# Feed-forward in three column chunks of 512, 512 and 384 instead of four of 352, with one bank each, and stationary halves and weights at one address remainder by 256 bytes

## The chip, the cores and the metric

The kernel runs on one core of one Trainium2 chip. The metric is the device time of one execution in microseconds (us). Three runs of the kernel before gave 1170.64, 1170.78 and 1171.21 us, so the median is 1170.78 us. Five engines work beside each other on the core: TensorE (PE: matmuls; PEld: its loads of the stationary operand), VectorE (DVE), ScalarE (ACT), GpSimd (POOL) and SyncE (SP, which here issues every DMA).

## What is computed

The input x has 2 x 2048 rows of 512 numbers, the context 2 x 77 rows of 512. First comes a cross-attention with 16 heads and a causal mask, then a feed-forward part in which every linear layer works on numbers rounded, in blocks of 16, to the eight sizes of FP4.

```python
x = x + xattn(layernorm(x), ctx, ctx, Wq, bq, Wk, bk, Wv, bv, Wo, bo)
h = layernorm(x)
gate = fp4_linear(h, w_gate)          # 512 -> 1408
y    = fp4_linear(h, w_up)            # 512 -> 1408
x = x + fp4_linear(silu(gate) * y, w_down)   # 1408 -> 512

def fp4_linear(x, w):                 # both operands rounded, the sum in fp32
    return einsum('bsk,nk->bsn', fp4_quant_dequant(x), fp4_quant_dequant(w))

def fp4_quant_dequant(x):             # blocks of 16 along the last dimension
    scale = maximum(max(abs(block)) / 6, 1e-12)
    return nearest_of([0, .5, 1, 1.5, 2, 3, 4, 6])(abs(block / scale)) * sign * scale
```

## The kernel before, in words

The 4096 rows are 32 tiles of 128 rows (t = 0 to 31). The program has two phases. The attention phase goes over the 32 tiles, one per turn, rounds the feed-forward weights in its gaps, and stores x after attention in DRAM (`x_dram`). The feed-forward phase goes over the 32 tiles again; its first four and last two turns are written out, the ones between are a hardware loop (`run`, L1275).

Every product is made of three matmuls (`split_matmuls`, L172): the operands are split into a high and a low half, and high x high, high x low and low x high are summed in one PSUM bank. L177, L178 and L179 are these three. A sum over 512 rows of the weight has four blocks of 128, so one chunk of columns costs 12 matmuls.

In turn a of the feed-forward phase TensorE does, in this order: `gate(a, c)` and `up(a, c)` for the chunks c of 352 of the 1408 columns (four chunks, 96 matmuls of 352 columns, into `g_ps` and `u_ps`, which have two banks each, used in turns); between them `scales_transposed(a-1)` (L1403), one transpose of the 120 block scales; and then `down(a-2)` (L1423), 33 matmuls of 512 columns into `d_ps`. The stationary operand is a block of the activation halves (`xnh`, `xnl` for gate and up; `hqh`, `hql` for down), the moving one the weights (`wguh`, `wgul`; `wd`). In the attention phase the query projection has `xnh`, `xnl` against `wqh`, `wql` in 12 matmuls of 512 columns, and the output projection `ath`, `atl` against `woh`, `wol` likewise.

ScalarE takes silu of a chunk of `g_ps` into `silu` (L1485), VectorE multiplies it with the chunk of `u_ps` into `hid` (L1583). A bank may be written again when the chunk two places earlier has been taken, so `gate` waits for `silu_ready` and `up` for `hid_ready` of chunk c-2. Then, one turn later, VectorE rounds `hid` to FP4 with per-block scales (`block_max` L121, `block_scale`, `invert`, `negate`, `divide`, `make_magic`, `add_magic`, `grid` L1586). The rounded values are transposed by a DMA (`hgt`). Their scales go over TensorE (L1410), ScalarE (`scale_rows`, L1511) and DRAM (`st_dram`, L1320) and come back spread over 16 partitions per block row (`scale_wide`), by eight DMAs of 16 partitions for x (L1333) and eight for h (L1340). VectorE multiplies the two (`hq_full` L1594, `x_full` L1627), and ScalarE and VectorE split the product in halves (`hq_high`, `hq_low`; `x_high`, `x_low`). The order on each engine is the order in which `iteration(a)` of that engine's part is written.

The first two gate chunks and the first up chunk of tile 0 are computed within the last turns of the attention (`first_gate`, `first_up`). Tile 1's halves lie in `hqh` and `hql`, over memory of the attention, so they wait until all of the attention's stores have landed (`attention_over`, L1283). The last tile is rounded in two parts of columns (`FIRST_PART`, `LAST_PART`) and transposed by TensorE (`last_transposed`, L1412).

Where tiles lie in the partition, as the address's remainder by 256 bytes (read from the built program of each):

| tiles | before | changed |
|---|---|---|
| xnh, xnl (stationary of gate, up, query) | 0, 0 | 128, 128 |
| wguh, wgul, start of the gate or up chunks | 128, 0, 128, 0 | 128, 128, 128 |
| wqh, wql (moving of the query projection) | 224, 224 | 128, 128 |
| ath, atl / woh, wol | 224 / 224 | 128 / 128 |
| hqh, hql / wd | 192 / 192 | 64 / 64 |

Of the kernel before, what the change touches and what calls it, by code (L numbers as in the profile page):

```python
# [16 lines left out]
P = 128  # L17
# [48 lines left out]
GU_N = 352  # L66
GU = FF // GU_N
# [139 lines left out]
class Shared:  # L207


    def __init__(self, ctx, nc):  # L210
# [9 lines left out]
        self.xn = sb("xn", [P, E])  # L220
        self.xnh, self.xnl = sb("xnh", [P, EC, P], F32R), sb("xnl", [P, EC, P], F32R)
# [123 lines left out]
def attention(nc, keep, k, f, x, ctx_in, Wq, bq, Wk, bk, Wv, bv, Wo, bo, w_gate, w_up, w_down, x1_dram, wd_dram, ws_dram):  # L345

    with ExitStack() as ctx:
# [9 lines left out]
        vext = sb("vext", [CTX, B, 2, HALF_HEADS, VW])  # L357
        wqh, wql = sb("wqh", [P, EC, E], F32R), sb("wql", [P, EC, E], F32R)
# [829 lines left out]
def feed_forward(nc, keep, k, f, over, x1_dram, wd_dram, st_dram, out):  # L1188

    with ExitStack() as ctx:  # L1190
# [3 lines left out]
        silu = sb("silu", [P, 2, GU_N])  # L1194
# [36 lines left out]

        FIRST_PART, LAST_PART = Part(None, 2 * GU_N), Part(2 * GU_N, None)

# [55 lines left out]

        def first_gate(pe, c):  # L1290
# [6 lines left out]
            cols = slice(c * GU_N, (c + 1) * GU_N)  # L1297
            split_matmuls(pe, g_ps[:, c, 0:GU_N], [
# [3 lines left out]
        def first_up(pe):  # L1302
            cols = slice(FF, FF + GU_N)
            split_matmuls(pe, u_ps[:, 0, 0:GU_N], [
                (xqh[:, d, :], xql[:, d, :], k.wguh[:, d, cols], k.wgul[:, d, cols]) for d in range(EC)
            ]).then_inc(up_done, 1)

        def sp_part(sp):
# [6 lines left out]
            def scales_out(t):  # L1315
                sp.wait_ge(rows_ready, t + 1)
                if reached(t):
                    sp.wait_ge(x_wide_loaded, 16 * (P // BLK) * t)
                    sp.wait_ge(wide_loaded, 16 * (P // BLK) * t)
# [8 lines left out]
            def x_scales_in(t):  # L1328
# [7 lines left out]
            def scales_in(t):  # L1336
                if reached(t):
                    sp.wait_ge(hqf_ready, t)
                for b in range(P // BLK):
                    sp.dma_start(scale_wide[b * BLK:(b + 1) * BLK, 0:FC, :].rearrange("p c k -> p (c k)"),  # L1340
                                 st_dram[b:b + 1, 0:FC * P].to_broadcast([BLK, FC * P])).then_inc(wide_loaded, 16)
# [12 lines left out]
            for a in range(T + 3):  # L1354
# [4 lines left out]
                if looped(a - 1):  # L1359
                    scales_out(a - 1)  # L1360
                    x_scales_in(a - 1)
# [19 lines left out]
        def pe_part(pe):  # L1381
            def gate(t, c):
# [4 lines left out]
                cols = slice(c * GU_N, (c + 1) * GU_N)  # L1387
                if reached(GU * t + c - 1):
                    pe.wait_ge(silu_ready, GU * t + c - 1)
                split_matmuls(pe, g_ps[:, c % 2, 0:GU_N], [  # L1390
# [3 lines left out]
            def up(t, c):  # L1394
                high, low = halves_of(t)
                cols = slice(FF + c * GU_N, FF + (c + 1) * GU_N)
                if reached(GU * t + c - 1):
                    pe.wait_ge(hid_ready, GU * t + c - 1)
                split_matmuls(pe, u_ps[:, c % 2, 0:GU_N], [
# [3 lines left out]
            def scales_transposed(t):  # L1403
# [3 lines left out]
                else:  # L1407
                    pe.wait_ge(first_cols_ready, 1)
                    pe.wait_ge(over.att_ready, 2 * T)
                pe.transpose(hq_ps[0:SB, 0, 0, :], scale_cols[:], ident[:]).then_inc(rows_done, 1)  # L1410

            def last_transposed(g):  # L1412
                pe.wait_ge(last_ready, 1 if g == 0 else 2)
                if g < 2:
                    pe.wait_ge(rows_ready, END)
                else:
                    pe.wait_ge(lastl_ready, g - 1)
                c0, c1 = HQ_GROUPS[g]
                for c in range(c0, c1):
                    transposed = pe.transpose(hq_ps[:, g % 2, c - c0, :], hquant.z[:, c * P:(c + 1) * P], ident[:])  # L1420
# [27 lines left out]
            def iteration(a):  # L1448
                if valid(a) and reached(a):
# [338 lines left out]
```

## Time and profile before

| | |
|---|---|
| median of 3 runs | 1170.78 us |
| the profiled execution: its own time | 1172.72 us |
| the profiled execution: span, first to last instruction | 1170.9 us |
| attention phase | about 0 to 434 us |
| feed-forward phase | about 434 to 1171 us |
| PE busy | 1151.4 us |
| DVE busy | 970.1 us |
| ACT busy | 482.4 us |
| POOL busy | 180.0 us |
| mean granted TensorE clock | 1.000 |

The page counts an engine as busy while at least one of its instructions runs. Matmuls overlap in the array, so a busy PE is not yet a PE at its peak: how fast it goes is read from the distance between the starts of two matmuls in a row, not from the duration shown for one. A row of the timeline has the start in us from the span's start, the duration in us, the engine, the line of the kernel, the operation, output<-inputs and the shape, and in brackets how long the engine was idle before it and who ended that.

### The profile page before, as it was taken

What the parts mean: (1) busy time and instruction counts of PE and PEld (TensorE: products, weight loads), DVE (VectorE), ACT (ScalarE), POOL (GpSimd) and SP (SyncE); (2) the same over time, 40 slices, a digit from 0 to 9 for tenths busy, and PEclk for the clock granted to TensorE, in tenths of its full rate; (3) what the DMA queues carried; (4) which work ended last, traced back from release to release, by engine and by line L of the source; (5) the groups of instructions that cost most, each with busy time, mean ns of one, the idle gap of its engine ahead of it and who ended that gap; (6) DMA issues with size and microseconds to landing.
All of it is one profiled execution on the core that took longest, in us unless ns stands there. A gap on an engine that the chain in (4) does not pass through costs nothing.

```text
span 1170.9 us, 21792 instructions
## 1 busy us (share of the span) xinstructions
PE 1151.4 (98%) x6916; PEld 1042.8 (89%) x6916; DVE 970.1 (83%) x1609; ACT 482.4 (41%) x1201; POOL 180.0 (15%) x305
## 2 busy tenths in 40 slices
PE   7899999999999989999999999999999999999998
PEld 6688888888888889999999999999999999999997
DVE  6778888888888877898888888888888888888865
ACT  3556656565666642333322333333333223323321
POOL 2433333333333310100000000000000000000000
PEclk9999999999999999999999999999999999999999
DMA  7133332333445327563454335444533554453352
GB/s 241 35 101 105 92 105 91 104 100 101 141 132 156 120 87 226 118 115 70 94 98 90 88 82 102 81 90 95 96 79 88 99 87 88 87 106 71 84 84 45
DMA packets 139473, 119.26 MB, mean 102 GB/s; under 512 B 91637, under 2 KB 102981, under 8 KB 139180
## 3 DMA queue, kind: packets, MB, share of 16 engines
q1 hardware_dynamic: 139436, 118.83, 43.2%
q8 instruction: 16, 0.26, 0.1%
q14 instruction: 21, 0.17, 0.1%
HBM read 74.47 MB, written 24.94 MB: 85 GB/s over the span
## 4 chain that ended last, share of the span: by engine, by line
PE 91%; DVE 4%; ACT 2%; issue 1%; DMA 1%; POOL 0%; SPq 0%; DVEq 0%; ACTq 0%; POOLq 0%
PE g_ps L177 7%; PE u_ps L177 7%; PE g_ps L178 7%; PE u_ps L178 7%; PE u_ps L179 7%; PE g_ps L179 7%; PE d_ps L1443 6%; PE d_ps L1444 6%; PE d_ps L1442 6%; PE o_ps L792 6%; PE s_ps L730 3%; PE s_ps L772 2%; PE w_ps L177 2%; PE q_ps L178 2%; PE q_ps L179 2%; PE q_ps L177 2%
## 5 line engine op out<-in xcount | busy, mean ns | idle before, releaser
L177 PE MATMUL g_ps<-wguh,xnh 128*128 128x352 f32 x496 | 162.4, 327 | 0.5 <-issue 0.5
L177 PE MATMUL u_ps<-wguh,xnh 128*128 128x352 f32 x496 | 159.9, 322 | 0.4 <-DVE hid L1583 0.4
L178 PE MATMUL u_ps<-wgul,xnh 128*128 128x352 f32 x496 | 159.8, 322 | 0.0
L178 PE MATMUL g_ps<-wgul,xnh 128*128 128x352 f32 x496 | 159.8, 322 | 0.0
L179 PE MATMUL u_ps<-wguh,xnl 128*128 128x352 f32 x496 | 159.6, 322 | 0.0
L179 PE MATMUL g_ps<-wguh,xnl 128*128 128x352 f32 x496 | 159.5, 322 | 0.0
L905 ACT ACTIVATE probs<-s_ps,nsmax 128x77 f32<-128x77 f32 x512 | 114.1, 374 | 88.1 <-DVE nsmax L997 88.1
L1583 DVE TENSOR_TENSOR hid<-u_ps,silu 128x352 f32<-128x352 f32 x128 | 66.9, 523 | 77.7 <-PE u_ps L179 75.5
L1444 PE MATMUL d_ps<-wd,hql 128*128 128x512 f32 x330 | 128.9, 391 | 0.0
L1443 PE MATMUL d_ps<-wd,hqh 128*128 128x512 f32 x330 | 128.9, 391 | 0.0
L1442 PE MATMUL d_ps<-wd,hqh 128*128 128x512 f32 x330 | 128.4, 389 | 0.0
L1485 ACT ACTIVATE silu<-g_ps 128x352 f32<-128x352 f32 x128 | 58.6, 461 | 133.5 <-PE g_ps L179 133.5
L276 POOL TENSOR_TENSOR nmean<-f_mv,minus_one 128x1 f32<-128x1 f32 x32 | 6.1, 192 | 637.7 <-DVE f_mv L271 637.7
L148 ACT ACTIVATE quant_magic<-quant_z 128x512 bf16<-128x512 f32 x65 | 41.1, 633 | 132.1 <-DVE quant_z L142 79.5
L177 PEld LDWEIGHTS g_ps<-wguh,xnh 128*128 128x128 f32 x496 | 93.1, 188 | 2.6 <-issue 0.9
L178 PEld LDWEIGHTS g_ps<-wgul,xnh 128*128 128x128 f32 x496 | 93.3, 188 | 1.1
L177 PEld LDWEIGHTS u_ps<-wguh,xnh 128*128 128x128 f32 x496 | 93.1, 188 | 0.8 <-DVE hid L1583 0.7
L179 PEld LDWEIGHTS u_ps<-wguh,xnl 128*128 128x128 f32 x496 | 93.4, 188 | 0.0
L179 PEld LDWEIGHTS g_ps<-wguh,xnl 128*128 128x128 f32 x496 | 93.4, 188 | 0.0
L178 PEld LDWEIGHTS u_ps<-wgul,xnh 128*128 128x128 f32 x496 | 93.2, 188 | 0.0
L792 PEld LDWEIGHTS o_ps<-vbd,probsT 128*128 128x128 f32 (+1 forms) x640 | 73.9, 191 | 5.1 <-issue 5.0
L792 PE MATMUL o_ps<-vbd,probsT 128*128 128x66 f32 (+2 forms) x640 | 78.2, 277 | 0.0
(177 smaller groups left out, 2524.6 us busy)
## 6 DMA issues: line engine op xcount, KB each, us to landing
scale_wide<-st_dram SPq DMA_DIRECT2D x248, 88.0 KB, 3.4
xin<-in_x_dram SPq DMA_DIRECT2D x32, 256.0 KB, 2.7
x_dram<-x SPq DMA_DIRECT2D x32, 256.0 KB, 2.2
xin<-x_dram SPq DMA_DIRECT2D x32, 256.0 KB, 2.7
out_dram<-y SPq DMA_DIRECT2D x32, 256.0 KB, 2.0
scale_wide<-st_dram SPq DMA_DIRECT2D x248, 32.0 KB, 1.8
w_wide<-ws_dram SPq DMA_DIRECT2D x30, 256.0 KB
wd_dram<-wd_out SPq DMA_DIRECT2D x11, 512.0 KB, 3.5
```

The costliest lines, as they stand in the source:

```text
L148: s.activation(self.magic[:, part.cols], self.z[:, part.cols], ACT.Copy, scale=ULP_SHIFT).then_inc(self.shifted_ready, 1)
L177: pe.matmul(out, lh, rh, start=(i == 0), stop=False)
L178: pe.matmul(out, lh, rl, start=False, stop=False)
L179: last = pe.matmul(out, ll, rh, start=False, stop=(i == n - 1))
L730: last = pe.transpose(s_ps[0:rows, i // 4, (i % 4) * P:(i % 4 + 1) * P], probs[:, at:at + rows], ident[:])
L792: last = pe.matmul(o_ps[:, half, h0 * VW:(h1 + 1) * VW], probsT[0:rows, i, :], vbd[0:rows, b, half, c, 0:(h1 - h0 + 1) * VW], start=(c == ...
L905: last = act.activation(probs[:, h * CTX:(h + 1) * CTX], s_ps[:, bank, i * CTX:(i + 1) * CTX], ACT.Exp, bias=nsmax[:, at:at + 1], scale=1.0)
L1442: pe.matmul(total, high[:, c, :], wd[:, 0, c, :], start=(c == 0), stop=False)
L1443: pe.matmul(total, high[:, c, :], wd[:, 1, c, :], start=False, stop=False)
L1444: summed = pe.matmul(total, low[:, c, :], wd[:, 0, c, :], start=False, stop=(c == FC - 1))
L1485: act.activation(silu[:, c % 2, :], g_ps[:, c % 2, 0:GU_N], ACT.Silu).then_inc(silu_ready, 1)
L1583: dve.tensor_tensor(hid[:, c * GU_N:(c + 1) * GU_N], u_ps[:, c % 2, 0:GU_N], silu[:, c % 2, :], ALU.mult).then_inc(hid_ready, 1)
```

## The change

The column chunks become 512, 512 and 384 wide, so gate and up of one tile have 72 matmuls, not 96. `g_ps` and `u_ps` have three banks each, one per chunk; `hq_ps` is gone, and the transposed scales go to `xn_ps`, those of the last tile to `g_ps`. A bank is taken again one tile later, and its wait names the chunk of the tile before. silu is written straight into `hid`, and waits for the division of the tile before (`z_ready`), which reads `hid`; the product is written in place. The two sets of eight spreading DMAs become one DMA each of 128 partitions. The transpose of the scales moves to the place between `gate(a, 0)` and `up(a, 0)` from turn 3 on, and behind `up(a, 0)` in turns 1 and 2. VectorE's and ScalarE's orders are rewritten for three chunks. Two unused tiles of 128 and 32 bytes per partition shift what is allocated behind them. The first part of the last tile is 1024 columns, not 704.

```diff
-GU_N = 352
-GU = FF // GU_N
+GU_COLS = [(0, 512), (512, 1024), (1024, FF)]
+GU = len(GU_COLS)
...
+        sb("ahead_of_xnh", [P, 32])
         self.xnh, self.xnl = sb("xnh", [P, EC, P], F32R), sb("xnl", [P, EC, P], F32R)
...
+        sb("ahead_of_wqh", [P, 8])
         wqh, wql = sb("wqh", [P, EC, E], F32R), sb("wql", [P, EC, E], F32R)
...
-        silu = sb("silu", [P, 2, GU_N])
...
-        g_ps = ps("g_ps", [P, 2, 512])
-        u_ps = ps("u_ps", [P, 2, 512])
-        hq_ps = ps("hq_ps", [P, 2, 4, P])
+        g_ps = ps("g_ps", [P, GU, 512])
+        u_ps = ps("u_ps", [P, GU, 512])
...
             def x_scales_in(t):
...
-                for b in range(P // BLK):
-                    sp.dma_start(scale_wide[b * BLK:(b + 1) * BLK, FC:SC, :].rearrange("p c k -> p (c k)"),
-                                 st_dram[b:b + 1, FC * P:SC * P].to_broadcast([BLK, EC * P])).then_inc(x_wide_loaded, 16)
+                sp.dma_start(scale_wide[:, FC:SC, :].rearrange("p c k -> p (c k)"),
+                             st_dram[:, FC * P:SC * P].unsqueeze(1).to_broadcast([P // BLK, BLK, EC * P])).then_inc(x_wide_loaded, 16)
...
             def up(t, c):
                 high, low = halves_of(t)
-                cols = slice(FF + c * GU_N, FF + (c + 1) * GU_N)
-                if reached(GU * t + c - 1):
-                    pe.wait_ge(hid_ready, GU * t + c - 1)
+                total, cols = up_of(c)
+                if reached(t):
+                    pe.wait_ge(hid_ready, GU * (t - 1) + c + 1)
+                else:
+                    pe.wait_ge(over.att_ready, 2 * T)
...
-                if reached(GU * t + c - 1):
-                    act.wait_ge(hid_ready, GU * t + c - 1)
-                act.activation(silu[:, c % 2, :], g_ps[:, c % 2, 0:GU_N], ACT.Silu).then_inc(silu_ready, 1)
+                if reached(t):
+                    act.wait_ge(hquant.z_ready, t)
+                total, cols = gate_of(c)
+                act.activation(hid[:, cols], total, ACT.Silu).then_inc(silu_ready, 1)
...
             def divide_last(part, done):
+                hquant.block_max(dve, hid[:], part)
                 hquant.block_scale(dve, done, part=part)
```

On TensorE, in the loop over the tiles, around the transpose of the scales, before:

```order
L179 MATMUL u_ps<-wguh,xnl 128x352
L1406 REGISTER_ALU [waits cols_ready]
L1410 MATMUL hq_ps<-ident,scale_cols 120x128 [waits rows_ready]
L177 MATMUL g_ps<-wguh,xnh 128x352 [waits silu_ready]
L178 MATMUL g_ps<-wgul,xnh 128x352
L179 MATMUL g_ps<-wguh,xnl 128x352
```

and in the changed kernel:

```order
L179 MATMUL g_ps<-wguh,xnl 128x512
L1423 MATMUL xn_ps<-ident,scale_cols 120x128 [waits rows_ready,cols_ready]
L177 MATMUL u_ps<-wguh,xnh 128x512 [waits hid_ready]
L178 MATMUL u_ps<-wgul,xnh 128x512
L179 MATMUL u_ps<-wguh,xnl 128x512
```

The transpose has moved ahead of the first up chunk, every gate and up matmul is wider, and the chunk behind it waits for `hid_ready` of the tile before.

On VectorE, in the second half of one turn of the loop, before (`quant_` tiles belong to the rounding of x two tiles ahead, `hql` to the low halves for the down product):

```order
L142 TENSOR_TENSOR quant_z<-xn,quant_ninv 128x512 [waits quant_ninv_ready]
L1601 TENSOR_TENSOR hql<-hqf,hqh 128x1408 [waits hqh_ready]
L1581 REGISTER_ALU
L1583 TENSOR_TENSOR hid<-u_ps,silu 128x352 [waits up_done,silu_ready]
L153 TENSOR_SCALAR quant_magic<-quant_magic 128x512 [waits quant_shifted_ready]
L157 SCALAR_TENSOR_TENSOR quant_z<-quant_magic,quant_z 128x512 [waits quant_magic_ready]
L1628 REGISTER_ALU
L1629 REGISTER_ALU [waits xgt_loaded]
L1630 TENSOR_TENSOR w_q<-xgt,scale_wide 128x512 [waits x_wide_loaded]
L310 SCALAR_TENSOR_TENSOR quant_magic<-quant_magic,quant_z 128x512 [waits quant_sum_ready]
L1581 REGISTER_ALU
L1583 TENSOR_TENSOR hid<-u_ps,silu 128x352 [waits up_done,silu_ready]
```

and in the changed kernel:

```order
L142 TENSOR_TENSOR quant_z<-xn,quant_ninv 128x512 [waits quant_ninv_ready]
L153 TENSOR_SCALAR quant_magic<-quant_magic 128x512 [waits quant_shifted_ready]
L157 SCALAR_TENSOR_TENSOR quant_z<-quant_magic,quant_z 128x512 [waits quant_magic_ready]
L1593 REGISTER_ALU
L1596 TENSOR_TENSOR hid<-u_ps,hid 128x512 [waits up_done,silu_ready]
L311 SCALAR_TENSOR_TENSOR quant_magic<-quant_magic,quant_z 128x512 [waits quant_sum_ready]
L1641 REGISTER_ALU
L1643 TENSOR_TENSOR w_q<-xgt,scale_wide 128x512 [waits x_wide_loaded,xgt_loaded]
L1593 REGISTER_ALU
L1596 TENSOR_TENSOR hid<-u_ps,hid 128x384 [waits up_done,silu_ready]
```

The low halves `hql` are made earlier in the changed turn, the rounding of x goes on without a product between its steps, and the last product of the turn stands alone behind `x_full`. `xnl` is made in the next turn, behind the block maximum of `hid`.

On SyncE, the DMAs of one turn, before (numbers stand for partitions x elements):

```order
L1313 DMA out_dram<-y 128x512 [waits y_stored,y_ready]
L264 DMA xin<-x_dram 128x512 [waits f_x1_loaded]
L1320 DMA st_dram<-scale_rows 120x128 [waits wide_loaded,x_wide_loaded,rows_ready]
L1333 DMA scale_wide<-st_dram 16x512 [waits xf_ready,rows_stored]
L1333 DMA scale_wide<-st_dram 16x512 x7
L1340 DMA scale_wide<-st_dram 16x1408 [waits hqf_ready]
L1340 DMA scale_wide<-st_dram 16x1408 x7
L1326 DMA_TRANSPOSE hgt<-hg 128x11x128 [waits hqf_ready,hquant_grid_ready]
L1351 DMA_TRANSPOSE xgt<-quant_magic 128x4x128 [waits xf_ready,quant_grid_ready]
```

and in the changed kernel:

```order
L1324 DMA out_dram<-y 128x512 [waits y_stored,y_ready]
L265 DMA xin<-x_dram 128x512 [waits f_x1_loaded]
L1331 DMA st_dram<-scale_rows 120x128 [waits wide_loaded,x_wide_loaded,rows_ready]
L1343 DMA scale_wide<-st_dram 128x1x512 [waits xf_ready,rows_stored]
L1350 DMA scale_wide<-st_dram 128x1x1408 [waits hqf_ready,rows_stored]
L1337 DMA_TRANSPOSE hgt<-hg 128x11x128 [waits hqf_ready,hquant_grid_ready]
L1361 DMA_TRANSPOSE xgt<-quant_magic 128x4x128 [waits xf_ready,quant_grid_ready]
```

Sixteen spreading DMAs have become two.

## Rows read from the trace of the kernel before

**Rows 1.** The page: busy time and share of the span per engine; the chain's shares

```profile
PE 1151.4 (98%) x6916; PEld 1042.8 (89%) x6916; DVE 970.1 (83%) x1609; ACT 482.4 (41%) x1201; POOL 180.0 (15%) x305
...
PE 91%; DVE 4%; ACT 2%; issue 1%; DMA 1%; POOL 0%; SPq 0%; DVEq 0%; ACTq 0%; POOLq 0%
```

**Rows 2.** Waits: engine, line, waited for: us in total, times, longest us

```profile
ACT silu L1485 <- PE g_ps L179: 133.5, 88, 3.4
...
DVE hid L1583 <- PE u_ps L179: 75.5, 86, 2.7
```

**Rows 3.** Timeline of PE over one tile of the loop: firsts of chunks

```profile
806.50 0.32 PE L177 MATMUL g_ps<-wguh,xnh 128*128 128x352 f32 x1
...
808.40 0.32 PE L177 MATMUL u_ps<-wguh,xnh 128*128 128x352 f32 x1
...
810.31 0.27 PE L1410 MATMUL hq_ps<-ident,scale_cols 128*120 128x128 f32 x1
810.33 0.41 PE L177 MATMUL g_ps<-wguh,xnh 128*128 128x352 f32 x1
...
812.35 0.32 PE L177 MATMUL u_ps<-wguh,xnh 128*128 128x352 f32 x1
...
814.28 0.32 PE L177 MATMUL g_ps<-wguh,xnh 128*128 128x352 f32 x1
...
818.08 0.33 PE L177 MATMUL g_ps<-wguh,xnh 128*128 128x352 f32 x1
...
821.93 0.39 PE L1442 MATMUL d_ps<-wd,hqh 128*128 128x512 f32 x1
...
829.45 0.32 PE L177 MATMUL g_ps<-wguh,xnh 128*128 128x352 f32 x1
```

**Rows 4.** Timeline of PE, query projection: the third matmul and the twelfth

```profile
403.35 0.40 PE L179 MATMUL q_ps<-wqh,xnl 128*128 128x512 f32 x1
...
405.45 0.39 PE L179 MATMUL q_ps<-wqh,xnl 128*128 128x512 f32 x1
```

**Rows 5.** Busy time in the tile of rows 3; then VectorE at its end

```profile
806.50:829.45 22.95, 22.95 (x132) 21.60 (x130) 19.33 (x28) 7.20 (x12) 1.08 (x4) 1.00 0.47 90
...
843.70 0.69 DVE L310 SCALAR_TENSOR_TENSOR quant_magic<-quant_magic,quant_z 128x512 bf16<-128x512 bf16 x1
845.14 0.53 DVE L1583 TENSOR_TENSOR hid<-u_ps,silu 128x352 f32<-128x352 f32 x1 [0.76 <-PE u_ps L179]
```

**Rows 6.** Issues (KB each, us to landing); timeline: a spreading DMA of 128 partitions

```profile
st_dram<-scale_rows SPq DMA_DIRECT2D x31, 60.0 KB, 1.6
...
407.70 0.62 SPq L499 DMA_DIRECT2D w_wide<-ws_dram  x1
...
411.54 1.18 POOL L587 TENSOR_TENSOR w_q<-grid_t,w_wide 128x512 f32<-128x512 bf16 x1 [6.73 <-DMA w_wide<-ws_dram]
```

**Rows 7.** Timeline: from the end of the attention to turn 3

```profile
434.35 0.32 PE L177 MATMUL u_ps<-wguh,xnh 128*128 128x352 f32 x1
435.79 0.32 SPq L465 DMA_DIRECT2D x_dram<-x  x1
439.61 0.27 ACT L1504 ACTIVATE scale_cols<-quant_scale 128x32 f32<-128x32 f32 x1 [4.10 <-DMA x_dram<-x]
...
447.31 1.62 DVE L122 TENSOR_REDUCE hquant_amax<-hid 128x88 f32<-128x1408 f32 x1
449.62 0.32 PE L1410 MATMUL hq_ps<-ident,scale_cols 128*120 128x128 f32 x1 [0.77 <-ACT scale_cols L1493]
...
461.39 0.40 PE L177 MATMUL g_ps<-wguh,xnh 128*128 128x352 f32 x1
...
485.34 0.32 PE L177 MATMUL g_ps<-wguh,xnh 128*128 128x352 f32 x1
```

**Rows 8.** Timeline of PE at the end: behind the third-last down product

```profile
1150.71 0.60 PE L1420 MATMUL hq_ps<-ident,hquant_z 128*128 128x128 f32 x4
1151.49 0.47 PE L1442 MATMUL u_ps<-wd,wguh 128*128 128x512 f32 x1 [0.18 <-DVE wgul L1601]
```

More of the change, by code:

```diff
@@ L1448, in iteration @@
             def iteration(a):
+                early = isinstance(a, int) and a < 3
                 if valid(a) and reached(a):
                     gate(a, 0)
+                if looped(a - 1) and not early:
+                    scales_transposed(a - 1)
+                if valid(a) and reached(a):
                     up(a, 0)
-                third = isinstance(a, int) and a == 2
-                if looped(a - 1) and not third:
+                if looped(a - 1) and early:
                     scales_transposed(a - 1)
@@ L1464, in iteration @@
                     up(a, 2)
-                    gate(a, 3)
-                    up(a, 3)
                 if valid(a - 2):
@@ L1551, in iteration @@
                     hq_high(a - 2)
+                if x is not None and reached(a):
+                    f.centre(act, x)
                 if valid(a):
@@ L1557, in iteration @@
                 if x is not None:
-                    f.centre(act, x)
+                    if not reached(a):
+                        f.centre(act, x)
                     act.wait_ge(xgt_loaded, 16 * (x - 2))
@@ L1582, in gate_times_up @@
                 dve.wait_ge(up_done, GU * t + c + 1)
-                dve.tensor_tensor(hid[:, c * GU_N:(c + 1) * GU_N], u_ps[:, c % 2, 0:GU_N], silu[:, c % 2, :],
-                                  ALU.mult).then_inc(hid_ready, 1)
+                lo, hi = GU_COLS[c]
+                dve.tensor_tensor(hid[:, lo:hi], up_of(c)[0], hid[:, lo:hi], ALU.mult).then_inc(hid_ready, 1)
             def grid(t):
@@ L1645, in iteration @@
                 h, x = looped(a - 1), rounded(a)
-                second, third = (isinstance(a, int) and a == one for one in (1, 2))
+                first, second = (isinstance(a, int) and a == one for one in (0, 1))
                 done = a
@@ L1649, in iteration @@
                     hquant.block_max(dve, hid[:])
+                if direct(a) and not (isinstance(a, int) and a == 2):
+                    x_low(a)
+                if h:
                     if reached(a - 1):
@@ L1665, in iteration @@
                     hquant.add_magic(dve, done)
+                    grid(a - 1)
+                if x is not None and not first:
+                    f.norm_stats(dve, x)
                 if valid(a) and not second:
                     gate_times_up(a, 0)
-                if h:
-                    grid(a - 1)
-                if x is not None:
+                if first:
                     f.norm_stats(dve, x)
-                if valid(a):
                     gate_times_up(a, 1)
-                if not reached(a):
                     first_low()
-                if third:
+                if second:
+                    gate_times_up(a, 1)
+                if looped(a - 2):
                     hq_low(a - 2)
@@ L1685, in iteration @@
                     f.divide(dve, x)
-                if looped(a - 2) and not third:
-                    hq_low(a - 2)
-                if valid(a):
-                    gate_times_up(a, 2)
-                if x is not None:
                     xquant.make_magic(dve, PIECES + x + 1)
                     xquant.add_magic(dve, PIECES + x + 1)
+                if valid(a) and not first and not second:
+                    gate_times_up(a, 1)
+                if x is not None:
+                    f.grid(dve, x)
                 if direct(a + 1):
                     x_full(a + 1)
-                if x is not None:
-                    f.grid(dve, x)
                 if second:
@@ L1701, in iteration @@
                     dve.wait_ge(cols_ready, END)
-                    hquant.block_max(dve, hid[:], FIRST_PART)
                     divide_last(FIRST_PART, T)
+                    hq_full(END - 1)
                     round_last(FIRST_PART, T)
-                    hq_full(END - 1)
                 if valid(a):
-                    gate_times_up(a, 3)
-                if direct(a + 1) and not second:
-                    x_low(a + 1)
-                if valid(a):
+                    gate_times_up(a, 2)
                     dve.wait_ge(hid_ready, GU * (a + 1))
             run(dve, iteration)
-            hquant.block_max(dve, hid[:], LAST_PART)
             hq_low(END - 1)
```

75 lines of the change are left out of this document (39 added, 36 removed).

## The prediction

> **What bounds the kernel now.** I read the busy times first: PE is busy for 98% of the span, VectorE for 83%, and the chain that ended last lies on PE for 91% [rows 1]. The waits say the same from the other side: the longest ones of the feed-forward phase are ScalarE and VectorE waiting for a gate or up chunk [rows 2]. Nothing large waits the other way. So I read the distance between the starts of matmuls in the timeline [rows 3]. One tile takes 829.45 - 806.50 = 22.95 us: gate and up take 821.93 - 806.50 = 15.43, the down product 829.45 - 821.93 = 7.52. PE doesn't wait in it, so a tile costs what its matmuls cost, and the question is what a matmul of 512 or 384 columns costs beside one of 352.
>
> Chunk 0 (remainder 128 against 0) takes 1.90 us for 12 matmuls, or 158.3 ns each. Chunk 3 (0 against 0) takes 3.85 us for 24, or 160.4 ns. Of the 33 down matmuls (512 columns, 192 against 192) one takes 227.9 ns. From 352 to 512 columns at one remainder that is 67.5 ns for 160 columns, 0.422 ns a column, which leaves a part of some 12 ns that does not depend on the width. That part is paid per matmul. The transpose of the scales costs the rest: 812.35 - 810.31 = 2.04 us for it and a chunk, some 0.11 more than the chunk alone.
>
> The query projection is the one place with 512 columns at differing remainders (0 against 224). Nine steps take 405.45 - 403.35 = 2.10 us, 233.3 ns each [rows 4]: 5.4 ns more than a down matmul.
>
> The Trainium skill (TensorE: Matmul & The Clock Gate, Back-to-back issue gap) gives the distance as N / 2.4 + 2.5 ns, with no word on addresses. The rows disagree: 227.9 ns, where it gives 215.8, at a granted clock of 1.00. By the page's fixed part an estimate of the saving is 24 x 2.5 ns a tile, 2 us in all.
>
> **The change, part by part.** (1) Wider chunks. Before, gate and up take 15.43 us a tile. After, 48 matmuls of 512 columns at one remainder cost 48 x 227.9 ns = 10.94 us, and 24 of 384 cost 24 x (160.4 + 32 x 0.422 = 173.9 ns) = 4.17 us; with the transpose's 0.11 that is 15.22 us. A tile saves 0.21 us and takes 22.74. The gain is small since the columns stay the same and only 24 fixed parts go, and of those some is given back: chunks 0 and 2 have been cheaper than the others. The trace has no 512-column matmul at 128 against 128, so it is bounded. From below: the fixed part of chunk 0, 2.1 ns less, 225.8 ns, which saves 0.10 more a tile. From above: the query's 233.3 ns, which costs 0.26 more, and then nothing is left. I take the down value, as both sides there have one remainder. For the 28 tiles of turns 3 to 30 that is 28 x 0.21 = 5.9 us.
>
> (2) The query projection comes to one remainder: 12 x 5.4 ns x 32 tiles = 2.1 us, from 0 to that. The output projection and the down product had one remainder already: nothing.
>
> (3) VectorE and ScalarE in the loop. VectorE is busy 19.33 of 22.95 us in a tile [rows 5]; four products of 0.53 become two of about 0.69 and one of about 0.56, so it loses 0.16. With the small gaps between dependent steps I lay its new turn end to end from the last up matmul: block maximum, `xnl`, division, `hq_full` end at about 7.2 us, `y` waits for the down product (7.5), the rounding of `hid` ends at 12.1, the first product stands ready at 13.1 when PE ends its chunk, `hql` ends at 15.4, x is rounded and `x_full` done at about 21.3, and PE's last chunk ends at 22.7. So VectorE still waits for PE at the end of a turn, about 1.4 us instead of 0.76 [rows 5]. PE's deadlines: `xnl` at about 2.9 us against 7.5, `hql` at 15.4 against 22.7. The new waits cost nothing there, as they name chunks of a tile ago, and silu's wait for the division is over (5.8) before the first gate chunk is (10.3).
>
> (4) Spreading DMAs. Sixteen issues become two. A DMA of the same 128 partitions and 256 KB takes 411.54 - 407.70 = 3.8 us from issue to its reader [rows 6]. In the new turn the scales are stored at about 13.0 us (copy done at 11.2, 1.6 us to land [rows 6]), so x's land at 16.8, while `x_full` comes at 20.6. h's are needed a turn later. Cost: nothing, gain nothing.
>
> (5) The entrance. The three chunks computed within the attention are now 12 x (227.9 - 158.3) = 0.83 us longer each, 2.5 in all, and the attention's last matmuls stand behind them. So the store of x goes out 2.5 us later than 435.79, and what waits for all stores starts at 442.1, not 439.61 [rows 7]. From there a chain over VectorE and ScalarE leads to the first transpose of scales: 449.62 - 439.61 = 10.0 us. It loses one product and its wait, 0.7 us, so the transpose comes at about 451.4 and PE stands still for some 1.8 us (0.77 before). Behind it only 9.7 us of tile 1 are left, which ends at 461.1 (before 461.39). But silu of tile 1 waits for the division now, the copy of the scales stands behind it in ScalarE's queue, the spreading and `x_full` follow, and `xnl` of tile 2 is ready at about 462.4: 1.0 later than before. In turn 3 `xnl` stands behind the block maximum (1.62 [rows 7]), while VectorE is still late: about 486.0 against 485.34 [rows 7]. The entrance loses 0.65 us, give or take 1.5, measured without part 2.
>
> (6) The end. Tile 31 saves 0.21; both parts of the first transposes stand together, ahead of the eight blocks of down, and the 0.18 us of waiting [rows 8] goes: -0.4 in all.
>
> Sum: -5.9 - 2.1 + 0.65 - 0.4 = -7.75 us. The profiled execution takes 1172.72 us for a span of 1170.9, 1.9 above the median of the runs; both less 7.8 are 1164.9 and 1163.0.
>
> **Rivals.** A. Another remainder pair is no better, and the 512-column matmuls cost 233.3 ns as in the query: +0.26 x 30 = 7.8, and part 2 goes: 1163.0 + 7.8 + 2.1 = 1172.9, or 1171 if only the gate and up matmuls behave so. For it: down's 227.9 was measured at 192, not at 128. Against it: two different pairs of tiles at one remainder (chunk 3, down) lie on one line of cost per column. 13%.
>
> B. What the remainder costs is larger for gate and up than I read, and at one remainder the fixed part shrinks below that of chunk 0, say to half (6 ns): 72 x 6 ns x 31 = 13 us more: 1150. Against it: chunk 3 and down have one remainder and pay 12 ns. 5%.
>
> C. Slower: the one spreading DMA. If it lands over 20.6 + 1.4 - 13.0 = 9.0 us after its issue, VectorE's turn becomes the bound, and every us beyond that costs a us in each of 30 tiles: at 10 us 1193. h's 704 KB stand behind x's in the same queue, so x itself is not delayed by them; 3.8 us [rows 6] speaks against. The Trainium skill (DMA: Bandwidth & Descriptors, Why a DMA increments its semaphore by 16 and not by 1) has the engine count as the largest number up to 16 that divides the outermost sizes of both sides: 8 here, 16 for each DMA before. No row here shows the count. 5%.
>
> D. The entrance or a VectorE order that I misjudge costs 3 to 5 us more, once: 1167. 10%.
>
> **How the numbers follow.** My forecast has 67%, 1163.0 us. Its own range with the bounds of part 1 and of the entrance is 1159 to 1167. The range that holds 8 in 10 goes to 1158.5 below and, as A pulls upwards, to 1169.5 above. What a measurement can tell from no change is about 0.2%, 2.3 us: from 1168.4 down is faster. Forecast, B and D lie there: 82%; A gives most of 'same', 12%; C and the upper part of A 6% slower.
>
> **What would show it.** Starts of matmuls in a gate chunk: 227 to 228 ns right, 233 wrong; a tile at 22.7 us; the query's steps at 228. VectorE's last product of a turn waits for PE, not the reverse. PE stands still once for 1.5 to 2 us at the first transpose and for about 1 before tile 2. A wait of PE for `xnl`, `hql` or `cols_ready` in the loop would make the forecast wrong, and so would a tile over 22.85.

## The result, and the profile after

The changed kernel takes 1167.09 us (median of 7, 1165.64 to 1168.09); the kernel before, in the same comparison, 1170.64 (7 runs, 1170.19 to 1171.57). The ratio is 0.9968, 95% interval 0.9959 to 0.9977: faster by 3.6 us. The forecast was 7.75 us faster, 1163.0 us. The profiled execution takes 1167.72 us for a span of 1165.9, 5.0 us shorter than the profiled one of before, which lay 2 us above its median. For this profiled execution the forecast was 1164.9 us, so by it 2.8 us are missing, by the medians 4.1.

From the page of the changed kernel, which answers to [rows 1]: span; busy time; the chain's shares; and a group of part 5 that had no idle time of this kind before (busy us, mean ns, idle before it and its releaser).

```profile
span 1165.9 us, 19668 instructions
...
PE 1144.9 (98%) x6148; PEld 976.5 (84%) x6148; DVE 969.0 (83%) x1577; ACT 475.3 (41%) x1169; POOL 203.7 (17%) x305
...
PE 91%; DVE 3%; DMA 3%; ACT 1%; issue 1%; SPq 0%; POOL 0%; DVEq 0%; ACTq 0%; POOLq 0%
...
L1453 PE MATMUL d_ps<-wd,hqh 128*128 128x512 f32 x330 | 128.5, 390 | 2.4 <-DMA wd<-wd_dram 2.4
```

PE is the bound as before, and DMA has grown from 1% to 3% of the chain. The last row names what the prediction does not have at all: TensorE waits once, 2.4 us, for a part of the down weights (a load into `wd`, which the kernel issues in three parts).

The loop first. The timeline of PE over one tile, first matmuls of the chunks, answers to [rows 3].

```profile
804.81 0.39 PE L177 MATMUL g_ps<-wguh,xnh 128*128 128x512 f32 x1
...
807.58 0.27 PE L1423 MATMUL xn_ps<-ident,scale_cols 128*120 128x128 f32 x1
807.60 0.48 PE L177 MATMUL u_ps<-wguh,xnh 128*128 128x512 f32 x1
...
810.43 0.39 PE L177 MATMUL g_ps<-wguh,xnh 128*128 128x512 f32 x1
...
813.15 0.39 PE L177 MATMUL u_ps<-wguh,xnh 128*128 128x512 f32 x1
...
815.87 0.33 PE L177 MATMUL g_ps<-wguh,xnh 128*128 128x384 f32 x1
...
817.98 0.33 PE L177 MATMUL u_ps<-wguh,xnh 128*128 128x384 f32 x1
...
820.06 0.39 PE L1453 MATMUL d_ps<-wd,hqh 128*128 128x512 f32 x1
...
827.55 0.39 PE L177 MATMUL g_ps<-wguh,xnh 128*128 128x512 f32 x1
```

A tile takes 827.55 - 804.81 = 22.74 us, the forecast's number; gate and up take 15.25 (forecast 15.22), down 7.49 (7.52). Chunk 1 takes (813.15 - 810.43) / 12 = 226.7 ns a matmul. The query projection, timeline of PE, third and twelfth matmul [rows 4]; and VectorE's last product of a turn [rows 5]:

```profile
400.98 0.39 PE L179 MATMUL q_ps<-wqh,xnl 128*128 128x512 f32 x1
...
403.02 0.40 PE L179 MATMUL q_ps<-wqh,xnl 128*128 128x512 f32 x1
```

```profile
843.07 0.56 DVE L1596 TENSOR_TENSOR hid<-u_ps,hid 128x384 f32<-128x384 f32 x1 [1.53 <-PE u_ps L179]
```

Nine steps take 2.04 us, 227 ns each. VectorE waits 1.53 us for PE at the turn's end (forecast 1.4), so it has not become the bound.

So what is missing lies ahead of turn 3. Timeline of the changed kernel from the attention's end to turn 3 [rows 7]:

```profile
436.27 0.32 SPq L467 DMA_DIRECT2D x_dram<-x  x1
438.92 0.26 ACT L1515 ACTIVATE scale_cols<-quant_scale 128x32 f32<-128x32 f32 x1 [2.91 <-DMA x_dram<-x]
448.19 0.31 PE L1423 MATMUL xn_ps<-ident,scale_cols 128*120 128x128 f32 x1
...
459.30 0.48 PE L177 MATMUL g_ps<-wguh,xnh 128*128 128x512 f32 x1 [1.04 <-ACT xnh L1542]
...
480.54 0.39 PE L1455 MATMUL d_ps<-wd,hql 128*128 128x512 f32 x1
483.36 0.50 PE L1453 MATMUL d_ps<-wd,hqh 128*128 128x512 f32 x1 [2.44 <-DMA wd<-wd_dram]
...
484.98 0.63 PE L177 MATMUL g_ps<-wguh,xnh 128*128 128x512 f32 x1
485.41 0.63 PE L178 MATMUL g_ps<-wgul,xnh 128*128 128x512 f32 x1
```

The first down product, which starts at 474.6, stops at 480.54 before its third part and goes on 2.82 us later. Then the first matmuls of turn 3 stand 0.43 us apart instead of 0.23. The table by stretch says why; busy times of PE, its loads, VectorE, ScalarE and GpSimd, then TensorE's granted clock, the DMA share and GB/s, first the changed kernel, then the one before:

```profile
485.00:490.00 5.00, 5.00 (x17) 3.93 (x16) 4.93 (x6) 1.99 (x3) 0.00 (x0) 0.69 0.33 104
```

```profile
485.00:490.00 5.00, 5.00 (x33) 4.91 (x32) 4.79 (x7) 2.53 (x6) 0.00 (x0) 1.00 0.00 0
```

A stretch of 3.41 us in the clock's record, from 484.69, was granted 0.5 (the 1.2 GHz level), 1.3 us after the stand had ended. The chunk takes 489.22 - 484.98 = 4.24 us where 2.77 is usual: 1.4 us more. The stand (2.82 less the usual 0.23) and the clock are 4.0 us together. The medians are 1167.1 - 1163.0 = 4.1 us from the forecast, but that the two numbers agree so well is in part chance: in the profiled executions only 2.8 us are missing, as the rest of the stretch up to turn 3 came out better than forecast (part 5 below).

Why is the part late? DMA issues between 466 and 480 us, KB and us to landing, before and after; then SyncE's queue after:

```profile
wd<-wd_dram SPq DMA_DIRECT2D x1, 1024.0 KB, 5.8
```

```profile
wd<-wd_dram SPq DMA_DIRECT2D x1, 1024.0 KB, 12.5
```

```profile
465.46 0.36 SPq L1331 DMA_DIRECT2D st_dram<-scale_rows  x1
470.17 0.61 SPq L1343 DMA_DIRECT2D scale_wide<-st_dram  x1
470.83 0.57 SPq L1355 DMA_DIRECT2D wd<-wd_dram  x1
471.50 0.59 SPq L1350 DMA_DIRECT2D scale_wide<-st_dram  x1
472.18 6.00 SPq L1337 DMA_TRANSPOSE hgt<-hg  x1
```

The load is issued at 470.83 and lands at 483.3. It has x's one spreading DMA (256 KB) ahead of it and h's (704 KB) behind it, 0.67 us later. The store of the scales, with 1.6 us to land before [rows 6], took 4.7 here, and issuing hg's transposition 6.00 us.

### The profile page after: what moved, and what is told of

It reads as the page before. It is cut to its first block, busy times and chain, and to the rows that moved or that the text cites. A ratio compares the mean times of both kernels' runs of the same rounds, so it can differ in the third digit from the quotient of the medians.

```text
span 1165.9 us, 19668 instructions
## 1 busy us (share of the span) xinstructions
PE 1144.9 (98%) x6148; PEld 976.5 (84%) x6148; DVE 969.0 (83%) x1577; ACT 475.3 (41%) x1169; POOL 203.7 (17%) x305
## 4 chain that ended last, share of the span: by engine, by line
PE 91%; DVE 3%; DMA 3%; ACT 1%; issue 1%; SPq 0%; POOL 0%; DVEq 0%; ACTq 0%; POOLq 0%
PE g_ps L177 7%; PE g_ps L179 7%; PE g_ps L178 7%; PE u_ps L177 6%; PE u_ps L178 6%; PE u_ps L179 6%; PE d_ps L1453 6%; PE d_ps L1455 6%; PE d_ps L1454 6%; PE o_ps L794 6%; PE s_ps L732 3%; PE w_ps L177 2%; PE s_ps L774 2%; PE w_ps L179 2%; PE w_ps L178 2%; PE q_ps L179 2%
## 5 line engine op out<-in xcount | busy, mean ns | idle before, releaser
L177 PE MATMUL g_ps<-wguh,xnh 128*128 128x512 f32 x372 | 140.4, 378 | 1.0 <-ACT xnh L1542 1.0
L177 PE MATMUL u_ps<-wguh,xnh 128*128 128x512 f32 x372 | 140.7, 378 | 0.0
L179 PE MATMUL g_ps<-wguh,xnl 128*128 128x512 f32 x372 | 139.7, 375 | 0.0
L178 PE MATMUL g_ps<-wgul,xnh 128*128 128x512 f32 x372 | 138.9, 373 | 0.0
L178 PE MATMUL u_ps<-wgul,xnh 128*128 128x512 f32 x372 | 138.2, 372 | 0.0
L179 PE MATMUL u_ps<-wguh,xnl 128*128 128x512 f32 x372 | 138.0, 371 | 0.0
L1496 ACT ACTIVATE hid<-g_ps 128x512 f32<-128x512 f32 (+1 forms) x96 | 53.9, 563 | 202.4 <-PE g_ps L179 197.9
L1596 DVE TENSOR_TENSOR hid<-u_ps,hid 128x512 f32<-128x512 f32 (+1 forms) x96 | 61.9, 644 | 55.1 <-PE u_ps L179 54.3
L177 PEld LDWEIGHTS u_ps<-wguh,xnh 128*128 128x128 f32 x372 | 69.8, 188 | 11.6
L179 PEld LDWEIGHTS u_ps<-wguh,xnl 128*128 128x128 f32 x372 | 69.8, 188 | 10.0
```

The lines of the kernel that those rows point to most:

```text
L177: pe.matmul(out, lh, rh, start=(i == 0), stop=False)
L178: pe.matmul(out, lh, rl, start=False, stop=False)
L179: last = pe.matmul(out, ll, rh, start=False, stop=(i == n - 1))
L1496: act.activation(hid[:, cols], total, ACT.Silu).then_inc(silu_ready, 1)
L1596: dve.tensor_tensor(hid[:, lo:hi], up_of(c)[0], hid[:, lo:hi], ALU.mult).then_inc(hid_ready, 1)
```

## The experiments

Theory: h's scales spread by one DMA of 704 KB delay the load of the third part, though it was issued ahead of them; the first down product comes to that part 3 us sooner than before and stands still; the clock halves behind the stand. Rivals: the load is simply issued too late; x's DMA or the traffic in general delays it; the clock halves for another reason; and, for the other terms, that the 512-column matmuls owe nothing to the remainders. Each group of four kernels shared its own runs of the kernel before, 1171.26 us (e1 to e4), 1170.57 (e5, e7, e9, e0) and 1170.85 (e10 to e13).

**e1: eight spreading DMAs each for x and h.** This is its core, done for both; the counts waited for follow.

```diff
-                sp.dma_start(scale_wide[:, 0:FC, :].rearrange("p c k -> p (c k)"),
-                             st_dram[:, 0:FC * P].unsqueeze(1).to_broadcast([P // BLK, BLK, FC * P])).then_inc(wide_loaded, 16)
+                for b in range(P // BLK):
+                    sp.dma_start(scale_wide[b * BLK:(b + 1) * BLK, 0:FC, :].rearrange("p c k -> p (c k)"),
+                                 st_dram[b:b + 1, 0:FC * P].to_broadcast([BLK, FC * P])).then_inc(wide_loaded, 16)
```

> The changed kernel with eight spreading DMAs again for x's scales and eight for h's, everything else as changed. Theory: the one DMA of h's 704 KB holds up what stands behind it in the same queue, so that the third part of the down weights lands 12.5 us after its issue and TensorE stands 2.4 us in the first down product and then runs 3.4 us at a clock of 0.5. With eight DMAs the third part lands in 5 to 7 us, the stand (480.54 to 483.36) and the half-clock stretch behind it go, the transposition of hg lands in 4 to 6 us instead of 9.8: 1167.1 - 2.4 - 1.4 = 1163 us. Rival (the load's place in the order does it, not the form of the DMA in front of and behind it): the third part still lands over 9 us after its issue and the time stays at 1167. Rival (the half clock comes from something else): 1164.5, with the stretch still there.

Measured: 1165.14 us (ratio 0.9951, 0.9935 to 0.9967). The third part lands in 5.9 us and TensorE does not wait for it; the clock between 480 and 490 us is 1.00. But the chain before tile 2 is later. PE's waits of e1 between 456 and 500 us:

```profile
PE g_ps L177 <- ACT xnh L1544: 1.9, 1, 1.9
```

The stand here is 1.9 us instead of 1.0, and a half-clock stretch follows it (459.52 to 462.94). Of the 4 us that the end of the other stand and its half clock should have given, 2.0 are left. So the load is late by the form of the spreading DMAs, as the theory says; the time is not explained by it alone, and what eight DMAs for x cost of their own is not shown.

**e7: eight for h alone**, x's single.

> The changed kernel with h's scales alone spread by eight DMAs again, x's by one. Theory (h's one DMA of 704 KB is what holds the third part of the down weights up): the part lands within 8 us, TensorE stands under 1 us there, no half clock behind it, the transposition of hg lands in 4 to 6 us: 1163.5 us. Rival (x's one DMA, or the transposition in front, holds it up too): landing over 10 us and a stand of over 2 us, 1167 us. Rival (eight issues of 0.46 us delay the stores of the next turn and with them tile 2 or 3, as in e1): 1165.

Measured: 1163.26 us (0.9931, 0.9918 to 0.9944). DMA issues from 455 to 490 us, two rows:

```profile
wd<-wd_dram SPq DMA_DIRECT2D x1, 1024.0 KB, 6.8
...
hgt<-hg SPq DMA_TRANSPOSE x2, 6.5
```

The part lands in time with x's one DMA still in front of it. So it is the change of h's DMA that delays it. Tile 2 waits 1.8 us for `xnh` here, without a half clock behind it.

**e2 and e13: the third part issued one turn earlier**, all spreading DMAs single. e13 is the same kernel, run beside e10 to e12.

```diff
-                    if a == 2:
-                        load_down(2)
...
+                if a == 1:
+                    load_down(2)
```

> The changed kernel, with the third part of the down weights issued one turn earlier, behind the first transposition of x (at about 462.7 us instead of 470.83). Nothing else moves. Theory (TensorE waits in the first down product only for this load): the wait goes, the half-clock stretch behind it too, turn 3 starts 2.4 us earlier: 1167.1 - 2.4 - 1.4 = 1163 us, at one spreading DMA each. Rival (something else ends late in that place, hqh or hql): the stand stays at over 1 us and has another releaser, 1166 us. Rival (the half clock does not follow the stand): 1164.5.

> e2 once more, beside the other three on one chip: the changed kernel with the third part of the down weights a turn early. 1163.1 us, no stand in the first down product, tile 22.74 us.

Measured: 1163.07 us (0.9933, 0.9921 to 0.9945) and 1164.13 (0.9940, 0.9926 to 0.9953). The load still takes 9.8 us to land, but is issued at 460.9, and nothing waits for it. Timeline of PE in e2, the first matmul of the attention's output projection behind 403 us and the first of turn 3, and the first of these in the kernel before:

```profile
404.42 0.47 PE L177 MATMUL w_ps<-woh,ath 128*128 128x512 f32 x1 [0.43 <-DVE atl L972]
...
480.68 0.47 PE L177 MATMUL g_ps<-wguh,xnh 128*128 128x512 f32 x1
```

```profile
408.18 0.47 PE L177 MATMUL w_ps<-woh,ath 128*128 128x512 f32 x1 [0.36 <-DVE atl L970]
```

Between the two lie 76.26 us, in the kernel before 485.34 - 408.18 = 77.16, in the changed one 484.98 - 405.83 = 79.15. The changed kernel's first profile has 79.15 - 76.26 = 2.9 us more than e2's here. This is the forecast's schedule without the failed step, and the version to keep: 3 to 4 us faster than the changed kernel, 7 to 8 faster than before. Its interval and e7's overlap, so nothing tells these two apart.

**e0: the changed kernel once more.**

> The changed kernel as it is, on the chip of the other three. 1167.1 us, with TensorE standing 2.8 us before the third part of the down weights and a half clock behind it. If the landing of that part varies from run to run, the stand in this profile differs from 2.8 us by more than 0.5.

Measured: 1167.39 us (0.9969, 0.9958 to 0.9981). PE's waits:

```profile
PE d_ps L1453 <- DMA wd<-wd_dram: 3.9, 1, 3.9
```

The load landed after 12.9 us; PE had got to its last matmul ahead of the third part 3.2 us sooner than in the first profile (477.30 against 480.54), so the wait is longer and turn 3 starts at 484.32, nearly where it did. A wait for a DMA takes back what was gained ahead of it. The half clock lasts 6.8 us here.

**e3: the kernel before with single spreading DMAs.** The diff is e1's the other way round, on the kernel before.

> The kernel before with this one part of the change: one spreading DMA each for x and h instead of eight (x's not for the last turn, and h's waits for the stored rows itself). Theory: the transposition of hg lands 4 to 6 us later than with eight (9 to 10 instead of 4.6 us), and the third part of the down weights late as well (10 us or more), but the first down product of this kernel starts 3.2 us later than in the changed one and comes to the third part only at about 483.7 us, so nothing waits: 1170.6 us within 0.7. Rival (the merged DMAs cost by themselves, in every turn): over 1172. Rival (they gain by themselves, since SP is free sooner): under 1169.

Measured: 1170.75 us (0.9998, 0.9989 to 1.0008), no change. The load lands after 12.1 us (row below) and no one waits: before, the slack hid it.

```profile
wd<-wd_dram SPq DMA_DIRECT2D x1, 1024.0 KB, 12.1
```

The packet and semaphore records in the traces show more of how the load is late. A load counts as landed when its sixteenth count has reached its semaphore: here at 483.32, and TensorE goes on at 483.36. In the changed kernel all 256 packets of the load (4096 bytes each) are over at 477.42, and eight of its counts have come by 477.33; the other eight come at 483.25 to 483.32. h's 128 packets (5632 bytes each) run until 482.53, and its own eight counts come at 483.33 to 483.38. In e3 it is the same: the load's packets are over at 475.14, eight counts are there by 475.61 and eight come at 481.42 to 481.50, behind h's last packet (480.73). In e7 the packets are over at 474.77 and all sixteen counts are there by 475.77. So by these records the data was not late; half of the counts were, and they came together with those of h's one DMA. One thing is not separated: in e1 and e7 the eight issues also put hg's transposition 4.5 and 4.8 us behind the load, where it is 1.35 us in the changed kernel and 3.2 in e3, so that the transposition has a part in the delay isn't ruled out.

**e4: the kernel before with the two unused stretches alone.**

```diff
+        sb("ahead_of_xnh", [P, 32])
...
+        sb("ahead_of_wqh", [P, 8])
```

> The kernel before with the two unused stretches of bytes alone: xnh and xnl at remainder 128, both query weights at 128. Chunks stay 352 columns, chunks 0 and 2 of the weights at 128, 1 and 3 at 0. Theory (part 2 of the prediction): the query projection's matmuls go from 233.3 to about 228 ns, 12 x 5.4 ns x 32 = 2.1 us in all, 1168.5 us. For the 352-column matmuls: if it is the pair of remainders that counts there, chunks 0 and 2 (158.3 ns) and 1 and 3 (160 to 161 ns) change places, and a tile costs the same; if the sameness costs nothing and it is the place of the chunk, each keeps its distance. Rival (the remainder has nothing to do with the query's distance): 1170.6.

Measured: 1169.80 us (0.9983, 0.9974 to 0.9992). Query steps are 227.8 ns, and from the first query matmul to the last output projections the attention takes 385.4 us, against 387.4 before: the 2.0 us of part 2. The time gained is 1.5 us by the medians and 2.0 by the ratio. In this profile a half-clock stretch of 6.8 us follows the 2.6 us that TensorE waits at the attention's end; the profile of before has the same wait at a clock of 1.00. Chunks 0 and 2 now take 1.92 us and chunk 1 and 3 1.90: they changed places.

**e12: as e2, without the query's stretch** (weights at 96, xnh at 128).

```diff
-        sb("ahead_of_wqh", [P, 8])
```

> As e2, without the second unused stretch alone: xnh, gate and up stay at 128, the query weights are at 96; the output projection keeps one remainder on both sides (96). Theory: query steps at 233 ns again, the attention 2.0 us longer, the tile at 22.74: 1165.1 us. Rival (a distance of 32 is free): 227.8 ns, 1163.1.

Measured: 1165.74 us (0.9958, 0.9945 to 0.9972), 1.6 over e13. Timeline of PE, third and twelfth query matmul:

```profile
401.97 0.40 PE L179 MATMUL q_ps<-wqh,xnl 128*128 128x512 f32 x1
...
404.07 0.39 PE L179 MATMUL q_ps<-wqh,xnl 128*128 128x512 f32 x1
```

2.10 us for nine steps, 233.3 ns, as before; the tile stays at 22.74. Part 2 holds, from both sides: taken alone (e4) and taken away (e12).

**e5: the changed kernel without both stretches** (xnh at 0, gate and up at 128).

```diff
-        sb("ahead_of_xnh", [P, 32])
...
-        sb("ahead_of_wqh", [P, 8])
```

> The changed kernel without the two unused stretches of bytes: xnh and xnl stand at remainder 0 beside gate and up weights at 128, the query weights at 224 beside 0. It measures rival A's price, 512-column gate and up matmuls at differing remainders. Theory (a differing remainder costs 5.4 ns on each 512-column matmul, as in the query projection before): gate and up steps at 233 ns, a tile at 22.74 + 48 x 0.0054 = 23.0 us, the query 1.7 to 2.1 us more: 1167.1 + 7.8 + 2.1 = 1177 us. Rival (the extra is the query projection's own): tile stays at 22.74, 1169 us. Rival (at 0 against 128 differing is cheaper, as chunks 0 and 2 were before): steps below 227 ns, 1167 or less.

Measured: 1177.34 us (1.0064, 1.0043 to 1.0085). Timeline of PE, the starts of a tile and of chunks 1:

```profile
807.36 0.39 PE L177 MATMUL g_ps<-wguh,xnh 128*128 128x512 f32 x1
...
813.03 0.40 PE L177 MATMUL g_ps<-wguh,xnh 128*128 128x512 f32 x1
...
815.82 0.39 PE L177 MATMUL u_ps<-wguh,xnh 128*128 128x512 f32 x1
...
830.35 0.39 PE L177 MATMUL g_ps<-wguh,xnh 128*128 128x512 f32 x1
```

The tile takes 22.99 us and chunk 1 232.5 ns a matmul. Rival A's price for a tile was right (+0.25 us, +0.26 forecast): wide chunks without the remainders are slower than the kernel before. The nearness of the median to the 1177 expected is in part luck: the six runs lie between 1173.20 and 1182.16 us, the profiled one at 1173.77, and what spreads them no trace shows. TensorE waits 2.2 us for the third part here too, with no half clock behind it.

**e11: as e2, xnh at 64 beside 128.**

```diff
-        sb("ahead_of_xnh", [P, 32])
+        sb("ahead_of_xnh", [P, 16])
```

> As e2, with the first unused stretch 64 bytes instead of 128: xnh and xnl at remainder 64 beside gate and up weights at 128; query weights and xnh again at one remainder (64), down at 0 on both sides. Theory (any difference of remainders costs the 512-column matmul 5 to 6 ns): tile 22.99 us as in e5, query steps stay at 228 ns: 1163.1 + 30 x 0.25 = 1170.7 us. Rival (it is a remainder by 64 that counts, 64 and 128 are the same by that): tile 22.74, 1163. Rival (the cost grows with the distance): a tile between 22.74 and 22.99.

Measured: 1163.98 us (0.9939, 0.9925 to 0.9952), like e13. Timeline of PE, two starts of a tile:

```profile
804.24 0.39 PE L177 MATMUL g_ps<-wguh,xnh 128*128 128x512 f32 x1
...
827.01 0.39 PE L177 MATMUL g_ps<-wguh,xnh 128*128 128x512 f32 x1
```

22.77 us: at most 0.03 over one remainder. My theory that any difference costs 5 to 6 ns fell here. Chunk 1 takes 228.9 ns (226.7 at 128 on both sides), while the 384-column chunk 2 of gate is some 2.5 ns a matmul cheaper (2.08 us instead of 2.11).

**e9: a gate chunk into the stand at the attention's end**, on top of e2.

```diff
+                if isinstance(a, int) and a == T:
+                    first_gate(pe, 0)
                 if valid(a - 2):
                     transpose_att(a - 2)
...
-                if isinstance(a, int) and a == T:
-                    first_gate(pe, 0)
```

> The changed kernel with the third part of the down weights issued a turn earlier (as in e2) and the first prefetched gate chunk placed ahead of the transposition of the attention's last output but one, where TensorE stands 2.8 us in every kernel so far, instead of behind it. Theory (TensorE's clock halves for 3.4 us because it stood there): the chunk starts about 1.2 us after the transposition of xn, the stand falls to about 1.2 us, and the granted clock stays at 1.0 around 415 us. What PE saves there (up to 1.6 us) the chain over VectorE and ScalarE to tile 2 mostly takes back, as the attention's tail is 1.5 us later: 1162.0 us, against 1163.1 of e2. Rival (the halving has nothing to do with that stand): the clock is 0.5 in the same place, 1163. Rival (the tail is what counts): the stands before the first transposition of scales and before tile 2 grow by 1.5 us together, 1164.5.

Measured: 1165.57 us (0.9963, 0.9950 to 0.9976), a miss. The row of PE where it stood, and the stretch behind it:

```profile
416.48 0.77 PE L177 MATMUL g_ps<-wguh,xnh 128*128 128x512 f32 x1 [4.88 <-ACT xnh L333]
```

```profile
416.00:420.00 4.00, 3.52 (x8) 2.81 (x9) 0.98 (x2) 0.26 (x1) 0.00 (x0) 0.50 0.01 4
```

I had taken `xnh` to be ready 1.2 us after the transposition. ScalarE makes it, and the softmax of the tile before and a copy stood ahead of it in its queue: it began at 414.94. The stand grew and the half clock with it, so the experiment says nothing on the clock without a stand.

**e10: the second part a turn early as well**, on top of e2.

```diff
                 if a == 0:
                     load_down(0)
+                    load_down(1)
...
-                if a == 1:
-                    load_down(1)
```

> As e2 (third part of the down weights a turn early), and the second part a turn early too, right behind the first at about 440 us. Theory (the landing of the down weights is now off the path, and what is left of the entrance is the chain to tile 2's xnl): the transposition of x in turn 1 goes out 0.9 us earlier and lands sooner, which only helps tile 3; the stand of 1.2 us before tile 2 stays: 1163 us, like e2 within 0.5. Rival (the 1.5 MB load in front of it was holding up the store of scales and tile 3): up to 0.5 us gained, 1162.5. Rival (the load now stands in front of turn 1's scales and delays the stores of x or the transposition of x for tile 2): over 1164, a longer stand before tile 2.

Measured: 1165.75 us (0.9956, 0.9941 to 0.9970); the last rival came. The row of VectorE that makes tile 2's x, and the one of PE that waits for it:

```profile
457.87 0.69 DVE L1642 TENSOR_TENSOR w_q<-xgt,scale_wide 128x512 f32<-128x512 bf16 x1 [1.89 <-DMA scale_wide<-st_dram]
```

```profile
460.05 0.77 PE L177 MATMUL g_ps<-wguh,xnh 128*128 128x512 f32 x1 [2.87 <-ACT xnh L1541]
```

The load, which took 13.3 us to land from 439.9, was still under way when the scales of turn 1 were stored at 450.26; that store took 3.1 us instead of 1.6. An early load is good only where the small transfers of the chain are not behind it.

## Why the forecast failed, step by step

1. Wider chunks: right, 22.74 us a tile as forecast. From the start of turn 3 to the end of the span it is 1170.9 - 485.34 = 685.6 us before and 1160.2 - 480.68 = 679.5 in e2: 6.1 less, where parts 1 and 6 say 6.3. The sum is right while the split was a little off: chunk 1's 226.7 ns lie below the 227.9 taken, gate's first chunk above (2.77 us, 230.8 ns a matmul), and up's first with the transposition takes the 2.85 us forecast.
2. Query projection: right (2.0 us against 2.1, e4 and e12).
3. VectorE and ScalarE in the loop: right, no wait of PE there. (By its own terms the products take 0.18 us less, not 0.16; nothing rests on it.)
4. **Spreading DMAs, "Cost: nothing, gain nothing": the step that failed.** I asked when the spread scales themselves are needed, and priced the DMA by a single one of 256 KB [rows 6]. I did not ask what else shares the queue while 704 KB go out in one piece. Rival C says even that h's 704 KB, as they stand behind x's in the queue, do not delay x's; the load also stood ahead of them and was delayed. It lands 6 to 7 us later (5.8 and 5.9 us to landing with eight DMAs, 6.8 with eight for h alone, 12.1 to 12.9 with one in e3, e5, e0 and the changed kernel), and TensorE stood 2.6 us and ran a chunk 1.4 us longer. Issued a turn earlier (e2) or with eight DMAs for h (e7), the kernel takes 1163.07 and 1163.26 us instead of 1167.09.
5. The entrance, "+0.65, give or take 1.5": it listed the deadlines of `xnl` and of the scales but not the third part's. Everything that made the first down product earlier (474.63, before 477.82) ran into it. Without the wait the entrance comes out 0.9 us shorter than before (76.26 against 77.16), not 0.65 longer: what waits for the stores starts at 438.92, where the forecast has 442.1 less the 2.0 of part 2, since the last store landed 438.92 - 436.27 = 2.65 us after its issue and not 3.8 as before, and PE does not stand at the first transposition (1.8 us forecast). So this term was 1.5 us too high, and in the changed kernel that hid part of the stand. That e2's median lies on the forecast (1163.07 against 1163.0) is therefore in part luck; the same kernel gives 1164.13 in e13.
6. The end: right; the eighth transposition of the last tile and the first down block follow one another without a wait, at 1145.91 and 1146.77.

Rival C named the right object, and the wrong victim. The Trainium skill (DMA: Bandwidth & Descriptors, Why a DMA increments its semaphore by 16 and not by 1) lets such a DMA run on 8 engines, which post one count each, with the rest added at issue. This trace agrees: each single spreading DMA leaves 9 events on its semaphore (279 for 31), each of the eight of before 16. VectorE waited for the scales once, 0.2 us; TensorE waited for the load beside them. Rival D's size (3 to 5 us, once, in the entrance) is what happened, by a cause that it does not name. The half clock behind a stand is in no part of the prediction: 1.4 us here. A second such stretch, at the attention's end (416.4 to 419.8), is in no part either: from the output projection's matmul at 405.83 to the first one of the projection's last tile (432.63) the changed kernel takes 26.80 us with it and, in e0, 25.92 us at a clock of 1.00.

What stays open: why half of the counts of a load wait for a DMA issued 0.67 us later, and what the transposition has to do with it. The profile has packets by size and time and not by engine. Nor is it settled when a stand is followed by a half clock: the same wait of 2.6 us at the attention's end is so in the profiles of the changed kernel, e1, e2, e4, e5, e7, e12 and e13, and not in those of before, e3, e0 and e11.

## What to carry to other kernels

When small DMAs are merged into one, list every transfer that is in flight beside it and the instruction that waits for each, with its deadline in the new schedule; the merged DMA's own readers are not enough. When a stage is made shorter, ask which one-time load was only just in time: the gain ends there, and a stand of TensorE of some 2 to 4 us can cost 1.4 us more through the clock (it did in the changed kernel, and did not behind e5's 2.2 us). Move such a load to where the queue is free, not simply to the front (e2 against e10).

## What the runs showed of the hardware that I had not expected

- The matmul's distance depends on the remainders in no simple way. At 512 columns: 226.7 ns at 128 and 128, 228.9 at 64 and 128, 232.5 at 0 and 128, 233.3 at 128 and 96 and at 0 and 224. At 352 columns the sign is the other way: a chunk takes 1.92 us at one remainder and 1.90 at differing ones, in before and, with places changed, in e4.
- With h's 704 KB in one DMA, a load of 1024 KB issued before it in the same queue lands after 12 us and more instead of 5.8, though its last packet ends 6.6 us after its issue: eight of its sixteen counts come only when the other DMA is through. The issue of hg's transposition behind it takes a median of 3.5 us instead of 1.4.
- A granted clock of 0.5 for 3.4 or 6.8 us came behind stands of 1.9 us and more (e1, e10, the changed kernel), and stayed away behind others of the same length (e7's 1.8 us, e5's 2.2, before's 2.6).
